# The embedding of an image transformer in 7 groups of 14 x 2 image rows of patches, and transpositions that write pairs of words into PSUM

### Which function is being tuned?

```python
def embed(x, W, b, pos_table, class_token):             # x: 64, 3, 224, 224; patches of 16 x 16
    tokens = einsum('bnf,fd->bnd', patchify(x), W) + b   # 196 patches, 768 values, to 192 channels
    seq = concatenate([class_token, tokens], axis=1)     # 197 tokens of an image
    return seq + pos_table

h = embed(...)
xn = layernorm(h)
xq = fake_quant(xn)                                      # scale = max|xn| / 127, over all images
qkv = einsum('bnc,oc->bno', xq, fake_quant(w_qkv)) + b_qkv
# q, k, v are quantised by their own maxima; softmax; products; projection
h = h + attention
h = h + experts(layernorm(h))
```

### Which lines change?

The embedding has 7 groups: a group is all 64 images x 2 rows of patches, 128 SBUF partitions, so there are 98 steps. Positions now differ from group to group: the table with the bias added is written to DRAM once and read back for each group, broadcast over the images, into a tile with two buffers. The tokens of an image are ordered by group, column of patches and row in the pair. The normalising transpositions write each pair of tokens of an image so that two steps lie interleaved in PSUM, and the rounding reads four words in a row and writes four tokens of each image. Products take the columns of 16 images x 28 tokens (29 in the first group). The register loops are written out. The memset of three rows of xq_t moves from VectorE to GpSimd, and the weights' maxima are taken earlier in the chain. Cut to its core:

```diff
-PB = 8
-ROWS = PB * SIDE
-NG = B // PB
+PB = 16
+NG = SIDE // 2
+ROWS = 2 * B
...
-        x = I["x"].rearrange("b c (hp r) w -> b hp c (r w)", r=PATCH)
-        h_dst = p.hD[:, 1:, :].rearrange("b (hp wp) d -> b hp (wp d)", hp=SIDE)
+        pos_in = p.sems(p.early, "a", "pos_in0 pos_in1")
+        x = I["x"].rearrange("b c (g e r) w -> g c b e (r w)", g=NG, r=PATCH)
+        h_dst = p.hD[:, 1:, :].rearrange("b (g e wp) d -> g b e (wp d)", g=NG, wp=SIDE)
...
-                def load(g, slot):
+                def load(g):
                     for ch in range(C_IMG):
-                        sp.dma_start(x_tile[:, slot, ch].rearrange("p r w -> p (r w)"),
-                                     x[bass.ds(g * PB, PB), :, ch, :]).then_inc(x_in[slot], 16)
-                load(0, 0)
+                        sp.dma_start(x_tile[:, g % 2, ch].rearrange("p r w -> p (r w)"), x[g, ch]).then_inc(x_in[g % 2], 16)
+
+                def positions(g):
+                    rows = p.posD[2 * SIDE * g:2 * SIDE * (g + 1), :].rearrange("(o e w) d -> o e (w d)", o=1, e=2)
+                    sp.dma_start(posb[:, g % 2].rearrange("p w d -> p (w d)"),
+                                 rows.broadcast_to([B, 2, SIDE * D])).then_inc(pos_in[g % 2], 16)
+                load(0)
+                sp.wait_ge(tab_out, 16)
+                positions(0)
                 sp.wait_ge(x_in[0], 48)
-                load(1, 1)
-
-                def body(i, last):
-                    for s in range(2):
-
-                        sp.wait_ge(xs_ready, 28 * i + 14 * s + 14)
-                        if not last:
-                            load(2 * i + 2 + s, s)
-
-                        sp.wait_ge(h_ready, 28 * i + 14 * s + 14)
-                        g = 2 * i + s
-                        sp.dma_start(h_dst[bass.ds(g * PB, PB)],
-                                     p.h[:, bass.ds(g * SIDE, SIDE), :].rearrange("p a d -> p (a d)")).then_inc(h_out, 16)
-                repeat(sp, NG // 2, body)
+                load(1)
+                positions(1)
+                for g in range(NG):
+                    sp.wait_ge(xs_ready, SIDE * (g + 1))
+                    if g + 2 < NG:
+                        load(g + 2)
+                    sp.wait_ge(h_ready, SIDE * (g + 1))
+                    if g + 2 < NG:
+                        positions(g + 2)
+                    sp.dma_start(h_dst[g], p.h[:, SIDE * g:SIDE * (g + 1), :].rearrange("p a d -> p (a d)")).then_inc(h_out, 16)
                 sp.wait_ge(h_out, 16 * NG)
...
+                pos = I["L0_tok_pos_table"]
+                act.dma_start(table, pos[1:, :].rearrange("(hp wp) d -> hp wp d", hp=SIDE)).then_inc(tab_in, 16)
+                act.dma_start(bias[:], I["L0_tok_b"].rearrange("(o d) -> o d", o=1).broadcast_to([2 * NG, D])).then_inc(tab_in, 16)
                 act.dma_start(w_tok[:], I["L0_tok_W"].rearrange("(k f) d -> f k d", f=128)).then_inc(w_in, 16)
...
+                act.dma_start(p.cls[:], I["L0_tok_class_token"].rearrange("a b d -> (a b) d").broadcast_to([128, D])).then_inc(cls_in, 16)
+                act.dma_start(crow[:], pos[0:1, :].broadcast_to([128, D])).then_inc(cls_in, 16)
+                act.wait_ge(tab_s, 1)
+                act.dma_start(p.posD[:].rearrange("(hp wp) d -> hp wp d", hp=SIDE), table).then_inc(tab_out, 16)
+                act.wait_ge(cls_s, 1)
                 act.dma_start(p.hD[:, 0, :], p.cls[0:B, :]).then_inc(cls_out, 16)
...
-
-                def tables():
-                    pool.wait_ge(pos_in, 16 * (PB + 3))
-                    pool.tensor_tensor(posb[:], posb[:], bias[:].rearrange("p (o d) -> p o d", o=1)
-                                       .broadcast_to([ROWS, SIDE, D]), ALU.add).then_inc(pos_s, 1)
-                    pool.tensor_tensor(p.cls[:], p.cls[:], crow[:], ALU.add).then_inc(pos_s, 1)
-
-                def body(i, last):
-                    for s in range(2):
-                        pool.wait_ge(x_in[s], 48 * i + 48)
-                        for w in range(SIDE):
...
+                for g in range(NG):
+                    s = g % 2
+                    pool.wait_ge(x_in[s], 48 * (g // 2) + 48)
+                    for w in range(SIDE):
+                        need(pool, tp_done, SIDE * g + w - 1)
+                        src = x_tile[:, s, :, :, w * PATCH:(w + 1) * PATCH].rearrange("p c r w -> p (c r) w")
+                        pool.tensor_scalar(xs[:, w % 2, :].rearrange("p (f w) -> p f w", w=PATCH), src, 1.0, 0.0,
+                                           ALU.mult, ALU.add).then_inc(xs_ready, 1)
...
-                repeat(dve, NG // 2, body)
+                dve.wait_ge(tab_in, 32)
+                dve.tensor_tensor(table, table, bias[:].rearrange("p (o d) -> p o d", o=1).broadcast_to([2 * NG, SIDE, D]),
+                                  ALU.add).then_inc(tab_s, 1)
+                dve.wait_ge(cls_in, 32)
+                dve.tensor_tensor(p.cls[:], p.cls[:], crow[:], ALU.add).then_inc(cls_s, 1)
+                for g in range(NG):
+                    dve.wait_ge(pos_in[g % 2], 16 * (g // 2) + 16)
+                    for w in range(SIDE):
+                        t = SIDE * g + w
+                        row = p.h[:, t, :]
+                        dve.wait_ge(mm_done, t + 1)
+                        dve.tensor_tensor(row, mm[t % 2][:, 0:D], posb[:, g % 2, w, :], ALU.add).then_inc(h_ready, 1)
+                        dve.wait_ge(h_ready, t + 1)
+                        if w == 0:
+                            need(dve, ag_done, t)
...
-        mx = p.sb("qkv_max", [128, NG, 5, PB // 2], F32, c)
+        mx = p.sb("qkv_max", [128, NG, 5, PAIRS], F32, c)
...
+
+        def columns(g):
+            return (1 + 2 * SIDE * g, 2 * SIDE) if g else (0, 2 * SIDE + 1)
...
+            @block.gpsimd
+            def _(pool):
+                pool.memset(x1[D1:KB], 1.0).then_inc(ones_ok, 1)
+                pool.wait_ge(ones_ok, 1)
...
-                    b = (7 * s + w2) % 2
+                def by_image(v):
+
+                    return v.rearrange("p a (b u e) -> p (a b) u e", u=2, e=2)
...
                     for u in range(2):
-                        nc.tensor.transpose(pa[b][:, u, 0:ROWS], y[:, b, u, 0:128], p.idf[0:ROWS, 0:ROWS])
-                        done = nc.tensor.transpose(pa[b][0:D1, 2 + u, 0:ROWS], y[:, b, u, 128:D], p.idf[0:ROWS, 0:ROWS])
+                        nc.tensor.transpose(by_image(pa[b][:, 0:2, :])[:, :, u, :], y[:, b, u, 0:128], p.idf[0:ROWS, 0:ROWS])
+                        done = nc.tensor.transpose(by_image(pa[b][0:D1, 2:4, :])[:, :, u, :], y[:, b, u, 128:D], p.idf[0:ROWS, 0:ROWS])
                     done.then_inc(t_done, 1)
...
+                    first, n = columns(g)
                     for k, (q, j) in enumerate(DOUBLES[d]):
                         m = slice(j * 128, j * 128 + chunk(j))
-                        o = pq[0:chunk(j), 2 * (d % 2) + k, 0:2 * SEQ]
-                        cols = bass.ds((PAIRS * g + q) * 2 * SEQ, 2 * SEQ)
-                        nc.tensor.matmul(o, cw0[:, m], p.x0f[:, cols], start=True, stop=False)
-                        last = nc.tensor.matmul(o, cw1[:, m], p.x1f[:, cols], start=False, stop=True)
+                        o = pq[0:chunk(j), 2 * (d % 2) + k, 0:PB * n].rearrange("p (b x) -> p b x", b=PB)
+                        images = slice(PB * q, PB * (q + 1))
+                        nc.tensor.matmul(o, cw0[:, m], x0[:, images, first:first + n], start=True, stop=False)
+                        last = nc.tensor.matmul(o, cw1[:, m], x1[:, images, first:first + n], start=False, stop=True)
                     last.then_inc(q_done, 1)
...
-                link(dve.memset(x1[D1:KB], 1.0))
...
+                dve.wait_ge(ld, 80)
+                link(dve.tensor_reduce(pm[:, 1:2], w_rows[:, 0:4, :], op=ALU.max, axis=AXL.XY, apply_absolute_value=True))
+                link(dve.tensor_reduce(cst[0:64, 12:13], w_rows[0:64, 4, :], op=ALU.max, axis=AXL.X, apply_absolute_value=True))
+                link(dve.tensor_tensor(pm[0:64, 1:2], pm[0:64, 1:2], cst[0:64, 12:13], ALU.max))
+                link(dve.tensor_reduce(pm[:, 2:3], w_tail[:, 0, :], op=ALU.max, axis=AXL.X, apply_absolute_value=True))
+                link(dve.tensor_reduce(cst[0:64, 13:14], w_tail[0:64, 1, :], op=ALU.max, axis=AXL.X, apply_absolute_value=True))
+                link(dve.tensor_tensor(pm[0:64, 2:3], pm[0:64, 2:3], cst[0:64, 13:14], ALU.max))
...
+                def spread(g, w2):
+                    t = g * (SIDE // 2) + w2
+                    b = t % 2
...
-                    for dst, src, rows in ((x0, pa[b][:, 0:2, 0:ROWS], 128), (x1, pa[b][0:D1, 2:4, 0:ROWS], D1)):
-                        to = dst[0:rows, bass.ds(g * PB, PB), 1 + 2 * SIDE * w2:1 + 2 * SIDE * (w2 + 1)]
-                        ins = dve.tensor_scalar(to.rearrange("p b (u hp) -> p u b hp", u=2),
```

(150 more changed lines are left out.)

44 lines of the change are left out of this document (10 added, 34 removed).

### What did one profiled run look like?

One profiled execution on the slowest core, in us unless ns is written; L12 is line 12 of the kernel. 1 busy time (PEld: TensorE's weight loads), 2 busy tenths in 40 slices (PEclk: granted clock), 3 DMA queues, 4 the chain that ended last, 5 costly groups with the idle time before them and its releaser, 6 DMA issues. The chain is left out here.

```text
span 2104.1 us, 51848 instructions
## 1 busy us (share of the span) xinstructions
PE 1513.8 (72%) x12472; PEld 1017.3 (48%) x12473; DVE 1461.4 (69%) x3645; ACT 1389.2 (66%) x3984; POOL 1173.1 (56%) x1918
## 2 busy tenths in 40 slices
PE   1999993885565565565378988688882999995653
PEld 1999992441111111111134444355541988884552
DVE  0555556897777777777556666788886777774996
ACT  0222221452999999999689998577762766664885
POOL 2333330004666666666255554277776788885897
PEclk9999996796555555555555555555555999997887
DMA  5434321000212222222254453544443455554785
GB/s 169 166 159 183 158 102 35 1 0 27 94 71 72 84 81 71 82 85 71 73 131 139 146 148 106 172 152 158 152 135 108 134 142 141 144 147 142 216 271 161
DMA packets 183980, 254.10 MB, mean 121 GB/s; under 512 B 28154, under 2 KB 147243, under 8 KB 180208
## 3 DMA queue, kind: packets, MB, share of 16 engines
q1 hardware_dynamic: 136256, 192.53, 29.8%
q0 software_dynamic: 19840, 39.17, 5.2%
q10 hardware_dynamic: 27808, 21.50, 3.2%
HBM read 140.66 MB, written 107.86 MB: 118 GB/s over the span
## 5 line engine op out<-in xcount | busy, mean ns | idle before, releaser
L984 ACT ACTIVATE exps_summed<-s,neg_shift 128x197 f32<-128x197 f32 x1184 | 482.7, 478 | 34.3 <-POOL neg_shift L851 32.9
L1021 DVE TENSOR_REDUCE score_max<-s 128x788 f32 (+2 forms) x320 | 284.9, 894 | 107.9 <-PE s L925 95.6
L984 ACT ACTIVATION_READ_ACCUMULATOR exps_summed<-s,neg_shift (+1 forms) x1184 | 304.5, 260 | 0.0
L1383 ACT ACTIVATE exps<-st,scalars 128x788 f32<-128x788 f32 (+1 forms) x320 | 246.3, 894 | 15.5 <-PE st L1292 15.4
L2064 POOL DMA_INDIRECT expert_sums<-y_tile,row_places x216 | 216.8, 1004 | 59.6 <-issue 28.8
L380 PE MATMUL mm<-w_tok,x_transposed 128*112 128x192 f32 x1344 | 238.6, 328 | 0.0
L324 ACT COPY x_transposed<-tp 128x672 f32<-128x672 f32 x112 | 80.5, 719 | 238.6 <-PE tp L371 238.6
L357 POOL TENSOR_SCALAR x_patches<-x_tile 112x768 f32<-112x768 f32 x112 | 93.1, 831 | 221.1 <-PE tp L371 181.7
L380 PEld LDWEIGHTS mm<-w_tok,x_transposed 128*112 128x112 f32 x1344 | 214.5, 178 | 0.2
L925 PE MATMUL s<-k_int,qk_int 16*128 16x197 bf16 x768 | 98.7, 355 | 139.0 <-ACT exps_summed L984 125.9
L1203 POOL TENSOR_SCALAR probs<-exps 128x788 bf16<-128x788 f32 (+1 forms) x160 | 130.1, 819 | 101.5 <-ACT exps L1383 101.2
(11 more groups left out here) (416 smaller groups left out, 4543.5 us busy)
## 6 DMA issues: line engine op xcount, KB each, us to landing
x_tile<-in_x SPq DMA_DIRECT2D x24, 1568.0 KB
z_tile<-listed_rows SPq DMA_DIRECT2D x108, 196.0 KB
v_ints<-v_slots SPq DMA_DIRECT2D x32, 480.0 KB, 2.5
v_slots_in<-v_ints SPq DMA_DIRECT2D x32, 480.0 KB, 3.6
q_ints<-qk_int SPq DMA_DIRECT2D x32, 295.5 KB, 2.6
k_ints<-k_int SPq DMA_DIRECT2D x32, 295.5 KB, 2.5
q_shifted<-q_ints SPq DMA_DIRECT2D x32, 295.5 KB, 3.7
k_ones<-k_ints SPq DMA_DIRECT2D x32, 295.5 KB, 4.5
```

Source lines behind the costliest of these rows:

```text
L984: act.activation(gone[:, v % 2, k], ps[v % 3][:, k, 0:SEQ], ACT.Exp, scale=alpha, bias=nb[:, s, to:to + 1], accum_out=p.lsum[:, bass.ds(n ...
L1021: dve.tensor_reduce(columns(m, u), src, op=ALU.max, axis=AXL.X).then_inc(max_done, 1)
L1383: act.activation(ex[:, v % 4, 0:size(u)], src, ACT.Exp, scale=alpha, bias=p.col(C_LNSA)).then_inc(e_ready, 1)
```

### What were the times without the change?

| what | value |
|---|---|
| time of the runs, median | 2109.23 us |
| time of the profiled execution | 2105.84 us, its span 2104.1 us |
| TensorE, products and transpositions, busy | 1513.8 us (72%) |
| VectorE busy | 1461.4 us (69%) |
| ScalarE busy | 1389.2 us (66%) |
| GpSimd busy | 1173.1 us (56%) |
| TensorE busy in the stretch 85 to 120 us, granted clock | 35.00 of 35 us, 1.00 |
| DMA in the stretch 85 to 120 us, share and rate | 0.43, 172 GB/s |
| VectorE busy in the stretch 425 to 450 us | 24.62 of 25 us |

### Did it help?

New time over old: 0.9662, so faster.

The changed kernel takes 2038.24 us (four runs, 2037.25 to 2039.29) where the kernel before takes 2109.64 us (four runs): a ratio of 0.9662, 95% interval 0.9645 to 0.9678, or 71.4 us less.

What follows compares the result with a forecast made beforehand. The embedding was taken as bound by TensorE from 50 us on. Savings of 29 + 21 + 9 + 2 = 61 us, or some 34 with the slower load, were weighed to 2053 us, range 2036 to 2076.

Steps and rivals of the forecast that it cites:

- Fewer, fuller steps: Embedding, bound by TensorE: 98 steps of 128 rows for 112 of 112, at 2.6 us each, 29 us less.
- The start: Wait before the embedding's first step, for image load and positions: 21 us less, or 9 less some 15 in stalls.
- the fast load: Image load on all 16 engines: first images by some 22 us, positions by 28; held likelier, two to one.
- The step that failed: Image load: bursts of 212 GB/s at share near 0.5 read as half the engines; outermost dimension 8 entries, new one 64.
- the slow load: Image load not shared by all 16 engines: images by 33 us, positions by 40, five groups lose 3 us each.
- The way to a slower kernel: Embedding: broadcast position reads drag the queue to 150 GB/s, kernel ends at 2162 us; slower given 0.04.
- The chain between the stages: Between the stages: the 10.6 us memset leaves VectorE's chain, maxima wait briefly for the weights' load; 9 us less.
- The normalising loop: VectorE's 98 spreads and 70 maxima for 112 and 80: 4 us less, one or two back through the longer tail.
- Paired writes and reordered reads: TensorE's paired writes to PSUM and the reordered reads: cost nothing that binds there.

### Why was the prediction right, and where it was not?

The prediction said 2053 us, range 2036 to 2076; measured were 2038.24 us, in the range but near its lower end. The causes of the 71 us are these. The embedding is bound by TensorE and got 14 of its 112 steps off by filling 128 rows in place of 112 (29.0 us between first and last step). VectorE's first step came at 26.85 us in place of 49.38 (22.5 us), and 12.5 us of that are the rate of the image load, 417 GB/s where it was about 212: when the changed kernel loaded as many bytes as 16 images x 8 rows of patches in place of 64 x 2, at 221 GB/s, the first step came at 39.38 us and the kernel took 13.0 us more. The other 10.0 us came with the rest of the change to the start. Behind them come the 11.0 us of a memset that left a chain.

- **Fewer, fuller steps: 29 us forecast, 29.0 measured.** A step was said to go from 2.53 to 2.6 us, since a product streams 192 columns whatever the rows and only the six transpositions grow. It takes 2.60 us, and a product's record is 328 ns in both kernels. With the image load at 221 GB/s the steps took 252.8 us in all, for 252.3, so the load's rate has no part in this.
- **The start: 21 us forecast with a fast image load, 9 with a slow one; 22.5 and 10.0 measured.** First images at 22 us and first step at 28 were said for the fast load; they came at 17.9 and 26.85. For a slow load 33 and 40 us were said; at 221 GB/s they came at 30.5 and 39.38. So the size of both cases was right, and the 12.5 us between them are shown by that run. The 10.0 us that are left were not run by themselves. What the traces show: the kernel before had eight transfers of the position table (1176 KB) beside its first images and moved 149 GB/s from 14 to 26 us; the changed kernel loads 147 KB of table, and reads the positions of its first group behind the images. With the table in one transfer and the 14 rows of patches outermost the old kernel's images landed at 35.7 us for 41.3.
- **The step that failed: the rate doubles because 16 engines carry the load and not 8 ("as if half of the engines carried it; its outermost dimension has 8 entries, the new one 64").** The share was read rightly: 8 entries outermost give 0.5, 14 give 0.88, 16 and 64 give 1.0. But the rate does not follow it. With the load of the changed kernel put as 8 images x 16 rows of patches it moved 120 GB/s, with 16 x 8 it moved 221 at a full share, and the kernel before with its 14 rows of patches outermost moved 203 with a share of 14 in 16. Only the transfer with 64 outermost on 128 partitions reached 417. That the rate came out at twice, as forecast, was luck: 16 engines alone would have left it at 221. The 16 x 8 load cost 13.0 us of the whole kernel, the 8 x 16 load some 99 us. The slow rates fit a count of places in SBUF, if an engine walks through consecutive partitions in step with the others, so that with engines 16 or 8 partitions apart up to two of them lie on one port at a time. By the Trainium skill, "SBUF — State Buffer", section "Door 1: The DMA port swizzle", bits 2 to 4 and 6 of the partition number choose one of 16 ports of 27.2 GB/s each; worked out from that, as an estimate, the loads of 8 x 16, 16 x 8 and 14 x 8 reach 4, 8 and 8 ports at a time, or 109, 218 and 218 GB/s, and the kernel before 8 ports with 8 engines, 218. The traces agree: 120, 221, 203 and 193 to 212. The 417 GB/s of the 64 x 2 load do not come out of this count: 16 engines with 8 consecutive partitions each would reach 8 ports, as the 16 x 8 load does, so it must be dealt out in another way, or the cause is another. By the Trainium skill, "DMA: Bandwidth & Descriptors", section "Why a DMA increments its semaphore by 16 and not by 1", a transfer runs on the largest number of engines up to 16 that divides the slowest dimension of both sides: 8, 14 and 16 here, and the shares agree.
- **Weighing in the slow load.** The sum with the fast load was 61 us, with the slow one 34, and the forecast of 2053 stands for 56; two to one, as the chances were put, gives 52, or 2057 us. Since the fast load came, setting the forecast between the two put it 5 us too high. (Of the 10 us between the sum of 61 and the 71.4 of the medians, some 8 are in the points here; the profiled executions themselves differ by 68.6 us.) The slow case also counted 15 us of stalls in later groups, at 212 GB/s for all transfers. With only the images slowed, to 221 GB/s, no stall came; at 120 GB/s stalls came, and made 61.5 of the 99 us.
- **The way to a slower kernel did not come.** It was that the broadcast reads of the positions hold the queue at 150 GB/s. In the profiled execution VectorE's idle time ahead of each of the 98 steps ended with a product and never with the positions.
- **The chain between the stages: 9 us forecast, 11.0 measured.** The memset's 10.6 us were there, less 2.4 us of waiting for the weights' load. Left out was a gap of 2.7 us ahead of the memset, in which VectorE waited for nothing that the profile shows. With the memset alone put back on VectorE the gap returned (2.68 us), and the kernel took 11.9 us more.
- **Left out: the last store.** The stage ends with a store of the last group, on which the next one waits. It is larger than before (1344 KB for 1176), but the stretch from the last step to VectorE's next instruction went from 8.7 to 5.9 us. That the store's rate did it is read from the traces and was not run by itself; the old kernel with its rows of patches outermost, whose image load moved 203 GB/s, kept 8.9 us there.
- **The normalising loop: 2 us forecast, 2.5 measured.** The maxima came out at 1082 ns as forecast (1.08), the roundings at 449 ns and not 410; VectorE's instructions overlap, and one rounding follows the other after about 0.40 us.
- **Paired writes and reordered reads: no cost forecast, none measured.** With transpositions that write their 128 words in one run the kernel took 2035.09 us against 2035.5, with 306 ns per transposition and 449 ns per rounding in both. By the Trainium skill, "Advanced Engine Details and Errata", section "PSUM Cachelines", every two consecutive elements should be contiguous for best throughput; the pairs keep to that, and the trace shows nothing lost. That section of the Trainium skill also says that any access pattern that is not contiguous slows products significantly; the transpositions that write in pairs did not slow.

What stays open: the ports are a count that fits four of the five rates and leaves the fast one unexplained; no run shows a port by itself. The way in which the transfer with 64 entries is dealt to the engines was not seen either, only its rate. With each dealing the addresses in DRAM changed too, and no run changed them alone. Against them speaks that 8 images with 14 rows of patches each moved 193 to 212 GB/s, and 8 images with 16 rows each, in rows of the same size, 120.

### What carries over to other kernels?

Before a load is taken to be limited by the chip, compare its rate with the DMA share: 212 GB/s at a share of 0.5, or 203 at 0.88, is a load that is dealt out badly (the changed kernel's image load moved 417), and the order of dimensions in the access pattern is what to change. Check the new pattern by its burst rate and not by its share, since a full share came with 221 as well as with 417 GB/s. And where one instruction's duration does not depend on the rows in use, as TensorE's product here, filling 128 rows shortens the stage by the share of steps saved.

### What did the hardware show that I had not expected?

- 5.5 MB into the same 128 partitions in rows of 14336 bytes moved at 120, 221 or 417 GB/s with the grouping of the source (8 images x 16 rows of patches, 16 x 8, 64 x 2), at shares of 0.52, 1.03 and 1.01.
- TensorE's granted clock fell where it had stood idle: with the 8 x 16 load it was busy for 18.62 of 35 us from 75 to 110 us, all of them before 95 us, and the clock was 0.84 on average there, a mix of its two levels (1.2 and 2.4 GHz); in the changed kernel it was busy all of 85 to 120 us at 1.00, which is 2.4 GHz.
- A memset of 3 partitions x 12608 elements took 10.56 us on VectorE and 10.60 on GpSimd, and on VectorE an unexplained 2.68 us stood ahead of it, in the kernel before and again where it was put back. The two together are 13.24 us, and with the memset off VectorE both were gone.
